# Norm products with 128 stationary columns, a table chain in steps, and a later request for the second value weight group

## The edit

The selection matrix grows from 31 to 143 columns, with the one column of ones in the same place, so that the stationary operand of a norm product has 128 columns in place of 16 and the product writes 128 rows of PSUM, of which 16 are read as before. The request for the weights of value group 1 waits until the third row block has landed, and the units of group 1 run three blocks behind those of group 0, with three left for the end. The table chain becomes a generator that is resumed once after each unit of group 2; the blocks of the first table follow two per unit once it is done.

```diff
--- before.py
+++ after.py
@@ -197,7 +197,7 @@
     att = sbA("att", [128, 32768], BF16)
     p01 = st.enter_context(ExitStack())
     sb01 = lambda name, shape, dt: p01.enter_context(nc.sbuf_tensor(name, shape, dt))
-    g_sel = sb01("g_sel", [128, 31], BF16)
+    g_sel = sb01("g_sel", [128, 143], BF16)
     g_nB = sb01("g_nB", [128, 4], F32)
     g_Bd = sb01("g_Bd", [128, NH], F32)
     g_bqT = sb01("g_bqT", [128, NH], F32)
@@ -375,7 +375,7 @@
         dm["w0"].inc(G.dma_start(g_ident[:], d_ident.ap()), 16)
         identtok = (dm["w0"], dm["w0"].v)
         W_load(("v", 0))
-        W_load(("v", 1))
+        W_load(("v", 1), (xsem[2], 16))
 
         wait(V, memtok)
         vop("reciprocal", g_c127[:], g_c127[:])
@@ -500,10 +500,13 @@
                 if b == NEARLY:
                     x7free[7] = [(sT, sT.v), (sS, sS.v), (sV, sV.v)]
             if b >= 2:
-                for g in range(2):
-                    v_unit(b - 2, g)
+                v_unit(b - 2, 0)
+            if b >= 5:
+                v_unit(b - 5, 1)
             if b == 10:
                 W_load(("v", 2), (sT, sT.v))
+        for b in range(NKB - 3, NKB):
+            v_unit(b, 1)
         bankfree[6], bankfree[7] = tfree
         lnend = (sS, sS.v)
         W_load(("v", 3), vlast[1])
@@ -577,15 +580,18 @@
             sop("activation", tsm[0:1, 0:1], g_c10k[:], AF.Ln)
             wait(V, (sS, sS.v))
             vop("tensor_scalar", tsm[0:1, 1:2], tsm[0:1, 0:1], -1.0 / 64.0, None, ALU.mult)
+            tok = (sV, sV.v)
+            yield
             bk = nbank[0] % 7
             nbank[0] += 1
-            wait(T, (sV, sV.v), bankfree[bk], postok)
+            wait(T, tok, bankfree[bk], postok)
             top("matmul", banks[bk][:, 0:1], g_ones_row[:], tsm[0:1, 1:2], start=True, stop=True)
             top("matmul", banks[bk][:, 128:128 + NT], g_ones_row[:], posr, start=True,
                 stop=True)
             wait(Sc, (sT, sT.v))
             sop("activation", sm(2), banks[bk][:, 0:1], AF.Identity)
             sop("activation", sm(3), g_jcol[:], AF.Exp, bias=0.0, scale=sm(2))
+            yield
             wait(V, (sS, sS.v))
             vop("tensor_scalar", sm(4), sm(3), 4096.0, None, ALU.mult)
             vop("tensor_scalar", sm(4), sm(4), RND, -RND, ALU.add, ALU.add)
@@ -637,6 +649,7 @@
                 ALU.mult, ALU.add)
 
         bvtok[2] = bv_load(2, vfree[2], vfree[3])
+        tsteps, tdone, tabq = tables(), [], list(range(NKB))
         for g in (2, 3):
             if g == 3:
                 bvtok[3] = bv_load(3, (sV, sV.v))
@@ -644,11 +657,16 @@
             for b in range(NKB):
                 v_unit(b, g)
                 wa_step()
-                if g == 2 and b == 0:
-                    tables()
-                if b > 0:
-                    table_block(b - 1, g - 2)
-            table_block(NKB - 1, g - 2)
+                if g == 2:
+                    if not tdone and next(tsteps, 1):
+                        tdone.append(1)
+                    for _ in range(2 if tdone else 0):
+                        if tabq:
+                            table_block(tabq.pop(0), 0)
+                else:
+                    table_block(b, 1)
+            while g == 2 and tabq:
+                table_block(tabq.pop(0), 0)
         vend = (sV, sV.v)
 
         qs = [W1f[:, i * 512:(i + 1) * 512] for i in range(2)]
@@ -711,7 +729,7 @@
             wait(T, stok)
             if w == 0:
                 wait(T, pNfree[0])
-            top("matmul", pN[0:16, :], g_sel[:, 15 - w:31 - w], sq[e3],
+            top("matmul", pN, g_sel[:, 15 - w:143 - w], sq[e3],
                 start=(w == 0), stop=(w == nw - 1))
             sqfree[e3] = (sT, sT.v)
             if w == nw - 1:
```

## What the kernel has to compute

```python
def _layernorm(x, axis=-1, eps=1e-5):
    m = jnp.mean(x, axis=axis, keepdims=True)
    v = jnp.var(x, axis=axis, keepdims=True)
    return (x - m) / jnp.sqrt(v + eps)

def _L0_attn_ref(x, Wq, bq, Wk, bk, Wv, bv, Wo, bo):
    q = x @ Wq.T + bq
    k = x @ Wk.T + bk
    v = x @ Wv.T + bv
    q, k, v = (split(q), split(k), split(v))        # 16 heads of 128
    cos, sin = _rope_tables(s)
    q = _apply_rope(q, cos, sin)
    k = _apply_rope(k, cos, sin)
    scores = jnp.einsum('bhqd,bhkd->bhqk', q, k) / jnp.sqrt(jnp.float32(D_HEAD))
    scores = jnp.where(causal[None, None], scores, NEG_INF)
    attn = jax.nn.softmax(scores, axis=-1)
    out = jnp.einsum('bhqk,bhkd->bhqd', attn, v)
    out = out.transpose(0, 2, 1, 3).reshape(b, s, D_MODEL)
    return out @ Wo.T + bo

x = x + _L0_attn_ref(_layernorm(x, axis=-1), Wq, bq, Wk, bk, Wv, bv, Wo, bo)
x = x + _L0_ffn_ref(_layernorm(x, axis=-1), w_gate, w_up, w_down)
```

## Baseline

| | |
|---|---|
| time, median of 3 runs (lowest to highest) | 5708.78 us (5138.81 to 5764.25) |
| profiled execution, its own time | 5141.18 us |
| its span on the slowest core | 5139.6 us |
| spans of the 8 cores | 5116.5 to 5139.6 us |
| PE busy | 4864.1 us, 95% |
| DVE busy | 2932.9 us, 57% |
| ACT busy | 1726.6 us, 34% |
| mean granted TensorE clock | 0.983 to 0.985 |

### Its profile

One profiled execution on the slowest core, in us unless ns is written; L12 is line 12 of the kernel. 1 busy time (PEld: TensorE's weight loads), 2 busy tenths in 40 slices (PEclk: granted clock), 3 DMA queues, 4 the chain that ended last, 5 costly groups with the idle time before them and its releaser, 6 DMA issues.

```text
span 5139.6 us, 61039 instructions; the slowest of 8 cores (5116.5 to 5139.6 us)
## 1 busy us (share of the span) xinstructions
PE 4864.1 (95%) x22702; PEld 2212.0 (43%) x23078; DVE 2932.9 (57%) x3535; ACT 1726.6 (34%) x2348; POOL 174.0 (3%) x304
## 2 busy tenths in 40 slices
PE   6989999999688999998999999999999999999999
PEld 3434434443333444444444444444444444444444
DVE  4545677777666545546646565677887864224120
ACT  3421356665555676673133333111111110000000
POOL 0000000000000000000000000000000000000000
PEclk9999999999899999999999999999999999999999
DMA  6757767678654333444677776578778736566543
GB/s 162 171 126 202 181 187 190 186 195 212 161 143 119 135 134 132 160 147 129 170 230 233 213 225 194 180 200 208 220 210 205 217 139 208 176 199 213 169 148 103
DMA packets 461816, 916.43 MB, mean 178 GB/s; under 512 B 134738, under 2 KB 243284, under 8 KB 424532
## 3 DMA queue, kind: packets, MB, share of 16 engines
q1 hardware_dynamic: 363332, 625.11, 42.5%
q0 software_dynamic: 70800, 211.86, 15.1%
q10 hardware_dynamic: 27392, 75.51, 5.2%
HBM read 767.67 MB, written 169.87 MB: 182 GB/s over the span
## 4 chain that ended last, share of the span: by engine, by line
PE 82%; DVE 10%; DMA 3%; ACT 2%; issue 2%; POOL 0%; ACTq 0%; DVEq 0%; SPq 0%; another core or an unknown queue 0%; POOLq 0%
PE big L84 39%; PE pb L84 21%; PE p2b L84 18%; DVE p_rinv L84 4%; PE p1b L84 4%; DVE p_cw L84 1%; DMA p_W<-WvT 1%; DVE p_lnS L84 1%; DVE att L84 1%; DMA p_R<-wuT 1%; ACT p_rinv L84 1%; DMA att<-vd 1%; DVE p_x L84 1%; ACT att L84 1%; DVE p_xr L84 1%
## 5 line engine op out<-in xcount | busy, mean ns | idle before, releaser
L84 PE MATMUL big<-p_xiT,p_wg 128*128 128x512 bf16 x4013 | 921.4, 380 | 4.4
L84 ACT ACTIVATE att<-big,g_negB 128x1024 bf16<-128x1024 f32 (+3 forms) x640 | 630.6, 985 | 314.3 <-PE big L84 305.5
L84 PEld LDWEIGHTS big<-p_xiT,p_wg 128*128 128x128 fp8e4 x4096 | 401.5, 98 | 482.9 <-issue 2.7
L84 PE MATMUL pb<-p_xiT,p_wg 128*128 128x512 bf16 x2008 | 460.0, 379 | 4.8 <-DVE p_hm L84 2.7
L84 PE MATMUL p2b<-p_xiT,p_wg 128*128 128x512 bf16 x2006 | 460.0, 379 | 4.4 <-DVE p_Cg L84 2.2
L84 ACT ACTIVATE p_ab<-p_hb 128x512 f32<-128x512 f32 x256 | 161.4, 630 | 782.1 <-DVE p_hb L84 782.1
L84 PE MATMUL pb<-att 128*128 128x512 bf16 (+3 forms) x1261 | 344.5, 354 | 35.1 <-DVE att L84 33.8
L84 PE MATMUL big<-att 128*128 128x512 bf16 (+3 forms) x1250 | 342.7, 355 | 27.8 <-DMA att<-vd 18.6
L84 PE MATMUL p2b<-att,g_onesb 128*128 128x512 bf16 (+3 forms) x1259 | 343.9, 354 | 11.2 <-ACT p_rinv L84 8.6
L84 ACT ACTIVATE p_sg<-p_tg 128x512 f32<-128x512 f32 x256 | 161.1, 629 | 549.7 <-DVE p_tg L84 549.7
L84 DVE TENSOR_SCALAR p_wp<-p_wf,p4a_tau 128x2048 bf16<-128x2048 f32 x184 | 236.6, 1286 | 179.8 <-DMA p_wf<-wgT 144.3
(11 more groups left out here) (220 smaller groups left out, 5906.3 us busy)
## 6 DMA issues: line engine op xcount, KB each, us to landing
p_R<-wgT SPq DMA_DIRECT2D x128, 512.0 KB, 4.5
p_R<-wuT SPq DMA_DIRECT2D x128, 512.0 KB, 4.6
p_wm<-wdT POOLq DMA_DIRECT2D x64, 1024.0 KB, 7.8
hd<-p_hb SPq DMA_DIRECT2D x256, 256.0 KB, 5.8
p_wf<-wdT SPq DMA_DIRECT2D x64, 1024.0 KB, 6.1
p_wf<-hd POOLq DMA_DIRECT2D x64, 1024.0 KB, 8.9
p_wg<-wdtd SPq DMA_DIRECT2D x128, 512.0 KB, 5.1
p_wf<-wgT SPq DMA_DIRECT2D x60, 1024.0 KB, 12.0
```

Source lines behind the costliest of these rows:

```text
L84: real = getattr(eng, meth)(*a, **k)
```

## Timing with the edit

Change in run time: -0.81%.

| | before | after |
|---|---|---|
| median of 5 runs | 5139.62 us | 5281.77 us |
| lowest to highest | 5135.75 to 5764.25 us | 5097.53 to 5730.50 us |
| runs compared | 5135.75, 5138.81, 5139.62 us | 5090.99, 5097.53, 5101.15 us |
| ratio of the runs compared | | 0.9919, 95% interval 0.9897 to 0.9942 |

The run of 5090.99 us is a sixth one. The ratio makes it 42 us less, with an interval of 30 to 53 us. The views after are of core 2, with 5073.5 us against 5139.6 us before.

What follows compares the result with a forecast made beforehand. The prediction took TensorE to set the pace in all three places, the change acting on idle time around products. It summed 5139 - 11 - 3.5 - 38 = 5087 us, range 5066 to 5128.

Steps and rivals of the forecast that it cites:

- The term for the norm product: In the 192 query and key units, each loses 0.21 us around the norm product, 40 us in all; 38 us taken.
- The reason given for it, the 16-column weight load: Around each norm product, the loss of 0.21 us per unit was put down to its weight load of 16 columns.
- The other candidates that the forecast named: At the norm product, its wait or switch of destination causes the loss, not its columns; then about 5125 us; no chance given.
- The term for the start: At the start, four group 0 units mostly cover TensorE's 13.41 us idle time for group 1's weights; 11 us gained.
- The worry that the later request would delay the weights: At the start, group 1's weights share bandwidth with the row blocks and may land a few microseconds later than 55.
- The term for the table chain: At the start of group 2, one more unit gets in front of TensorE's 15.42 us wait; 3.5 us gained.
- The sum, 52 us: Whole kernel: 11, 3.5 and 38 us come off 5139 us, giving 5087 us, 1.0% faster.
- The ways to the other side: Group 1's weights land so late that TensorE stalls longer, and the norm product gains nothing: about 5145 us; no separate chance.

## Afterwards

### Why the prediction was right

The kernel became 42 us faster (ratio 0.9919, interval 0.9897 to 0.9942), where 52 us were forecast, and the main cause is the norm product. With 16 columns it kept two weight loads, its own and the one behind it, from running under the products ahead of them, 0.21 us in each of 192 units. With that part alone in the kernel before, the stage of these units went from 744.0 to 707.3 us; with it alone put back in the kernel after, from 707.7 to 742.6 us.

- **The term for the norm product, 38 us: right, 36.3 us measured.** It was read as 3.88 us from norm product to norm product less 17 products of 0.216 us. After, the distance is 3.67 us, just that sum. The 0.216 us does not come out of the trace line that the forecast named, 62 products in 13.98 us, as it stands: the program has 64 products there, two records are missing, and the next product starts 13.82 us after the first. VectorE left room for the shorter unit, as forecast (busy 537 of 700 us on core 2). ScalarE was not looked at, and there some of the gain went: the distance alone makes 39 us over the stage, and TensorE's waits for ScalarE grew: what the distances exceed the usual one by adds up to about 9.5 us per core before and 12.5 after (an estimate from the timelines of eight and five cores). The longest wait on core 1, near the 160th unit, was 5.81 us before and is 8.99 us after.
- **The reason given for it, the 16-column weight load: half right.** Columns are what counts, but not by the length of the load. A load of 127 columns takes 137 ns, one of 16 columns 87 ns, and the long one costs nothing. With the column count run from 16 to 128 the distance has two levels, 3.87 to 3.89 us up to 64 columns and 3.67 us from 65 on. That is where the program's matmuls turn from a part of the array to all of it, so the likely mechanism is the change between the two around each norm product. This is argued and not shown: a run that sets array part and column count apart was not made. The other candidates that the forecast named, the wait ahead of the norm product and its switch of destination, are excluded: both are the same with 64 and with 65 columns.
- **The term for the start, 11 us: right in size, 8 to 12 us measured, and in part luck.** The units of group 0 ahead of the first of group 1 cover the 13.4 us wait for the second weights. The forecast took 11 us without a sum. What comes off the 13.4 us is a new wait of 4.05 us behind a ScalarE copy and up to 1.7 us of the old one. The low clock behind the stall is not gone either, only shorter: the unit behind the new wait takes 5.09 us on core 2, at a granted clock of 0.72, where the one behind the stall took 6.34 us at 0.56, and a unit at the full clock takes 3.6 us. Against the profiled execution before, the gain to the end of group 1 is 11.8 us; against the kernel before with the norm product alone changed, whose start is the same, it is 7.8 us. The worry that the later request would delay the weights had no object: with the request at its old place and the lag kept, group 1 ends at 310.1 us where it ends at 309.5. The lag makes the gain, and the request has no part in it.
- **The term for the table chain, 3.5 us: right, 4.2 us measured.** TensorE still waits until the bias row has landed and VectorE gets to the chain's first step; one more unit of 3.5 us stands ahead of that wait, which goes from 14.8 to 10.3 us in the mean of the cores. The rest of these 4.5 us is the bias: VectorE's wait for it was 15.2 us in the mean before and is 14.2 us after. With the chain whole again, 3.8 us come back.
- **The sum, 52 us, against 42 in the time.** The stages of the cores read give the forecast 52 us, and the interval of the time, 30 to 53 us, holds it, so the two need not disagree. The forecast also went from a core's gain to the slowest core's without a step. In the three runs after, the mean of the eight cores is 5079.7 us and the slowest core lies 11 to 20 us above the mean of its run; in the profiled execution before the mean is 5128.1 us and the slowest core 11.5 us above it. So the mean core gained 48 us, and a wider spread between cores may have taken some of it. With one such execution before, that is not shown, and what makes one core of a run later than the others was not looked into.
- **The ways to the other side** did not come: the stall at the start was not longer, and the denser stage was not given back later. From the last norm product to the end it is 3810.1 us before and 3809.2 after.

### What to carry to other kernels

A small matmul between large ones should be priced by the distance that it adds and not by its own duration or the busy share: here both were recorded as 0.38 us long, and TensorE counted as busy nearly throughout. If weight loads next to a product with a narrow stationary operand do not start under the product ahead, try widening that operand with zero columns to over 64: here it gave the overlap back and cost nothing but rows of PSUM that nobody reads. Where an engine waits in order for a transfer, independent units put ahead of the wait are worth at most their own length: one unit of 3.5 us ahead of the chain's wait brought 3.3 to 4.2 us, and some 17 us of work ahead of a wait of 13.4 us brought 8 to 12 us. Before a stage is made denser, the engines that feed it should all be looked at, and not only the busiest.

### What the runs showed of the hardware

- A weight load in bf16 took 87 ns at 16 columns, 93 at 32, 107 at 64, 124 at 96 and 137 at 127, and 98 ns at 128: about 0.45 ns per column, and a drop of 39 ns at the full width.
- A product of 64 or fewer columns between products of 128 cost 0.41 to 0.43 us of TensorE's time (its distance less 16 x 0.216 us); one of 65 or more cost 0.21 us, the same as any other product.
- Behind a wait of 15 us at the table chain the granted clock was near the lower of its two levels, 1.2 of 2.4 GHz: 0.55 over the first unit on core 2 before and 0.57 on core 5 with the chain whole again, where the 16 products that otherwise take 3.6 us took 6.48 and 6.27 us. Behind the wait of 13.41 us at the start it was 0.56, and the unit took 6.34 us; after, behind a wait of 4.05 us, it was 0.72 from 55.0 to 61.2 us, and the unit took 5.09 us for 15 recorded products.
